# A two-layer graph attention kernel: values and their copy-out for two graphs at once, flips in halves, another order on every engine

## The chip, the cores and the metric

One core of one Trainium2 chip. The time is that of one execution on the device, in microseconds; before has 2339.82 us as the median of 3 runs (2336.93 to 2341.52).

## The reference

128 graphs of 128 nodes, 256 features, 8 heads of 32. Layer 0 is masked attention with a residual and a layernorm behind it; layer 1 is a pre-norm transformer block whose attention has a bias of 0.1 on edges.

```python
# layer 0
q, k, v = x @ Wq + bq, x @ Wk + bk, x @ Wv + bv          # split in 8 heads
scores = where(adj == 0, -inf, q k^T / sqrt(32))
y = softmax(scores) v @ Wo + bo + x
x = layernorm(y) * gamma + beta
# layer 1
n = layernorm(x) * ln1_g + ln1_b                          # q, k, v of n
bias = where(adj > 0, 0.1 * adj * adj, -inf)
x1 = x + softmax(q k^T / sqrt(32) + bias) v @ wo + bo
n2 = layernorm(x1) * ln2_g + ln2_b
out = x1 + gelu(n2 @ w1 + b1) @ w2 + b2
```

## The kernel before

Four graphs (G = 4) make one batch of 512 columns; there are NB = 32 batches. Each engine has a `body(i)`, a list of calls written out by hand, which is run for i from -1 to 34: unrolled at both ends, as a hardware loop for i from 5 to 30. `body(i)` works on batch i in layer 0 (called X), on batches i-1 and i-2 in layer 1 (Y) and on batches i-2 and i-3 in the MLP, so one turn carries four batches in different stages. `exists(b)` leaves out what falls off either end. The order of the calls is the order of execution on that engine; engines meet through semaphores alone.

Large products run in fp32r with both operands split in a high and a low part, three matmuls per chunk (`split_mm`, L414). `qkv` makes q and k as 128x512 products and v as 128x256 ones; `mlp_up` (8 parts of 6 matmuls of 512 columns) and `mlp_down` (4 parts of 24 of 256 columns) are the MLP, `out_proj` the product with Wo. All of them, and the transposes `flip_rows` (T1, T2: rows to columns ahead of layer 1's attention and of the MLP, L425), write one of three PSUM banks in turn. `JOBS` is the list of these jobs in PE's order; job n of the list uses bank n mod 3 and waits (`open_job`) until the job three places before has been read out.

Attention, per graph g of a batch, in PE's words: `scores` (L374, matmuls on 64 rows of the array, two at a time) into two banks `ps_s`; DVE adds the mask and takes the row extreme (`mask_scores`, L718, four heads per call); ACT exponentiates and sums (`exp`, L531); DVE inverts the sums (`recip`, L729); POOL scales (`normalise`, L863); PE transposes the probabilities (`flip`, L390, two times four heads into the banks `ps_t`); ACT and DVE each copy one of these banks to `pt` (`copy_pt`, L539 and L734); PE multiplies with v (`values`, L406: matmuls of 32 columns of the array, four at a time, into the bank `ps_o`, of which one graph uses the first half); ACT copies `ps_o` out as the high part (`out_hi`, L545) and DVE makes the low part (`out_lo`, L741). `pm` and `pt` hold two graphs, by g % 2. `values` waits for `out_lo` of the graph before, because there is one `ps_o`.

Other names: `x_hi` (L595) and `x_lo` (L754) split the next batch's x; `hi` (L585) and `lo` (L748) split what T1 and T2 transposed; `qk_hi_out` and `qk_lo` (L763, L767) do so for q and k, `v_out` (L774) copies v; `pad_k` (L871) is POOL's part of k; `mask0` (L691) turns the adjacency of a batch into layer 0's mask, `mask1` (L699, L702, L704) into layer 1's; `residual` is L786; `norm_stats` is L799 to L807 and ends with an addition of eps to the variance, from which POOL makes the root (`root`, L878), and `norm_rows` (L814) normalises; `scale_y0`, `shift_y0`, `add_bo0`, `add_bo1` and `add_b2` (L892) are whole-batch operations of POOL on 128x1024; `gelu` (L602, L608) runs on ACT and `split_h` (L916) on POOL.

## Time and profile before

| | us |
|---|---|
| median of 3 runs (lowest, highest) | 2339.82 (2336.93, 2341.52) |
| the profiled execution | 2341.47 |
| its span, first to last instruction | 2339.7 |
| busy: PE, DVE, ACT, POOL | 2217.5, 1867.4, 1848.4, 1619.8 |
| busy: weight loads (PEld, beside PE) | 1906.6 |

The span is told from the first to the last instruction of the program. Busy times are sums over the span; a matmul's end is modelled and matmuls overlap, so the starts of matmuls are what to read, and a busy PE is not one at its peak. A start-to-start time is what an instruction takes of its engine. Idle time "issue" has no releaser that the profile could name.

### The profile page before, as it was taken

What the parts mean: (1) busy time and instruction counts of PE and PEld (TensorE: products, weight loads), DVE (VectorE), ACT (ScalarE), POOL (GpSimd) and SP (SyncE); (2) the same over time, 40 slices, a digit from 0 to 9 for tenths busy, and PEclk for the clock granted to TensorE, in tenths of its full rate; (3) what the DMA queues carried; (4) which work ended last, traced back from release to release, by engine and by line L of the source; (5) the groups of instructions that cost most, each with busy time, mean ns of one, the idle gap of its engine ahead of it and who ended that gap; (6) DMA issues with size and microseconds to landing.
All of it is one profiled execution on the core that took longest, in us unless ns stands there. A gap on an engine that the chain in (4) does not pass through costs nothing.

```text
span 2339.7 us, 58882 instructions
## 1 busy us (share of the span) xinstructions
PE 2217.5 (95%) x19008; PEld 1906.6 (81%) x19008; DVE 1867.4 (80%) x7045; ACT 1848.4 (79%) x5902; POOL 1619.8 (69%) x1165
## 2 busy tenths in 40 slices
PE   6789999999999999999999999999999999999987
PEld 5678888888888888888888888888888888888776
DVE  5798888888888789887889888889888879888741
ACT  4678889878888888888888888888888978888862
POOL 2567787667777677777677777676778676778742
PEclk7899999999999999999999999999999999999998
DMA  4001101101100101100101110101110101100000
...
DMA packets 80767, 72.78 MB, mean 31 GB/s; under 512 B 3008, under 2 KB 72256, under 8 KB 80704
## 3 DMA queue, kind: packets, MB, share of 16 engines
...
## 4 chain that ended last, share of the span: by engine, by line
PE 89%; DVE 4%; issue 4%; POOL 2%; ACT 1%; DMA 0%; DVEq 0%; POOLq 0%; SPq 0%; ACTq 0%
PE ps_j L414 62%; PE ps_s L374 10%; PE ps_t L390 8%; PE ps_o L406 6%; PE ps_j L425 3%; DVE pm L718 1%; DVE actl L748 1%; POOL pm L863 1%; ACT pm L531 0%; POOL hl L916 0%; PE ps_o L344 0%; POOL kp1l L871 0%; DVE stats L799 0%; DMA pm<-in_wv 0%; ACT kp0h L573 0%
## 5 line engine op out<-in xcount | busy, mean ns | idle before, releaser
L531 ACT ACTIVATE pm<-pm,nmax 128x128 f32<-128x128 f32 x2048 | 795.6, 398 | 81.0 <-DVE nmax L718 76.7
L863 POOL TENSOR_TENSOR pm<-pm,rinv 128x512 f32<-128x512 f32 x512 | 544.3, 1081 | 431.9 <-DVE rinv L729 431.8
L718 DVE CUSTOM_DVE_ANT_0 pm<-ps_s,m 128x128 f32<-128x128 f32 x2048 | 464.7, 284 | 58.0 <-PE ps_s L374 49.1
L531 ACT ACTIVATION_READ_ACCUMULATOR pm<-pm,nmax 128x1 f32 x2048 | 400.8, 196 | 0.0
L916 POOL TENSOR_TENSOR hl<-hf,hh 128x512 fp32r<-128x512 f32 x256 | 343.2, 1344 | 40.7 <-ACT hf L608 28.8
L390 PE MATMUL ps_t<-ident,pm 128*128 128x128 f32 x2048 | 275.7, 278 | 21.5 <-POOL pm L863 21.2
L414 PE MATMUL ps_j<-w2h,hh 128*128 128x256 f32 x1024 | 292.3, 285 | 2.8 <-POOL hl L916 2.8
L414 PE MATMUL ps_j<-w2h,hl 128*128 128x256 f32 x1024 | 288.3, 282 | 0.0
L414 PE MATMUL ps_j<-w2l,hh 128*128 128x256 f32 x1024 | 288.3, 282 | 0.0
L545 ACT ACTIVATE oth<-ps_o 128x256 fp32r<-128x256 f32 x256 | 98.8, 386 | 225.4 <-PE ps_o L406 225.2
L390 PEld LDWEIGHTS ps_t<-ident,pm 128*128 128x128 f32 x2048 | 231.3, 142 | 42.8 <-POOL pm L863 30.8
L741 DVE TENSOR_TENSOR otl<-ps_o,oth 128x256 fp32r<-128x256 f32 x256 | 107.3, 419 | 155.9 <-ACT oth L545 155.8
L414 PE MATMUL ps_j<-acth,w1h 128*128 128x512 f32 x512 | 212.3, 415 | 10.8 <-DVE actl L748 6.6
L602 ACT ACTIVATE hh<-ps_j,b 128x512 fp32r<-128x512 f32 x256 | 176.8, 691 | 49.8 <-PE ps_j L414 34.7
L406 PE MATMUL ps_o<-pt,v 128*32 128x128 f32 x4096 | 166.6, 281 | 49.4 <-issue 45.0
L414 PE MATMUL ps_j<-acth,w1l 128*128 128x512 f32 x512 | 206.6, 404 | 0.0
L414 PE MATMUL ps_j<-actl,w1h 128*128 128x512 f32 x512 | 206.3, 403 | 0.0
L414 PEld LDWEIGHTS ps_j<-w2h,hh 128*128 128x128 f32 x1024 | 194.3, 190 | 8.2 <-POOL hl L916 3.2
L414 PEld LDWEIGHTS ps_j<-w2l,hh 128*128 128x128 f32 x1024 | 194.5, 190 | 0.0
L414 PEld LDWEIGHTS ps_j<-w2h,hl 128*128 128x128 f32 x1024 | 194.2, 190 | 0.0
L754 DVE TENSOR_TENSOR actl<-xTr,acth 128x512 fp32r<-128x512 f32 x64 | 77.6, 1252 | 140.8 <-ACT acth L595 140.7
L871 POOL TENSOR_TENSOR kp1l<-hf,pair 128x1024 fp32r<-128x1024 f32 x64 | 121.2, 1894 | 84.4 <-DVE hf L767 84.4
...
## 6 DMA issues: line engine op xcount, KB each, us to landing
...
```

The source lines that it names most:

```text
L374: last = mm(ps_s[c][:, pair_of].rearrange("p (h n) -> p h n", h=2), q[l][hq][rows, k, gs], kp[l][hk][rows, k, :, gs], start=(t == 0), stop ...
L390: last = nc.tensor.transpose(ps_t[c][:, j * N:(j + 1) * N], pm[:, g % 2, c * HC + j, :], ident[:, :])
L406: last = mm(ps_o[j * HD:(j + 1) * HD, (h // HC) * N:(h // HC + 1) * N], v[l][:, g, h * HD:(h + 1) * HD], pt[:, g % 2, place(h), :], start= ...
L414: last = mm(out, pick(parts[a], c), wpick(wparts[b], c), start=(n == 0), stop=(n == len(terms) - 1))
L531: last = nc.scalar.activation(pm[:, g % 2, h, :], pm[:, g % 2, h, :], ACT.Exp, bias=nmax[:, g % 2, h:h + 1], scale=-1.0, accum_out=rsum[:, ...
L545: nc.scalar.activation(ot[0][:, :, g * N:(g + 1) * N], ps_o[:, 0:C * N].rearrange("p (c q) -> p c q", c=C), ACT.Copy).then_inc(ot_hi[l], 1)
L602: nc.scalar.activation(hh[0][:, m, :], src[:, :], ACT.Gelu, bias=b1[:, m:m + 1])\
L718: last = nc.vector.tensor_tensor_reduce(out=pm[:, g % 2, h, :], in0=ps_s[c][:, j * N:(j + 1) * N], in1=m[:, g, :], scale=1.0, scalar=3e38, ...
L741: tt(ot[1][:, :, cols_g], ps_o[:, 0:C * N].rearrange("p (c q) -> p c q", c=C), ot[0][:, :, cols_g].bitcast(F32), ALU.subtract).then_inc(ot ...
L863: tt(pm[:, g % 2, hs, :], pm[:, g % 2, hs, :], rinv[:, g % 2, hs].rearrange("p (h a) -> p h a", a=1).to_broadcast([P, HC, N]), ALU.mult).t ...
L871: tt(kp[l][1][:, c, :, :], hf[:, c:c + 1, :].to_broadcast([P, 2, T]), pair[:, :].rearrange("p (o a) -> p o a", a=1).to_broadcast([P, 2, T] ...
L916: tt(hh[1][:, m, :], hf[:, m % 2, :], hh[0][:, m, :].bitcast(F32), ALU.subtract).then_inc(h_lo, 1)
```

## The change

- `values(l, b, half)` does two graphs (half 0 is graphs 0 and 1) in one call: 2 x 8 heads into the whole of `ps_o`, with one wait for the `out_lo` of the half before and one signal at its end. Within it, each graph waits for its own two copies.
- `out_hi` and `out_lo` copy 512 columns at once, once per half; their semaphores count halves, and `out_proj` waits for its half.
- `flip(l, b, g, c)` does one half (four heads), so the two halves stand apart in PE's order where the order wants it.
- JOBS and the bodies of PE, ACT, DVE and POOL have another order; the bodies also begin at another point of the turn. On DVE `mask0` stands between the two masks of Y's graph 2 (before: ahead of `copy_pt` of X's graph 3), and `norm_rows` 2 behind the masks of X's graph 3 and `qk_lo(Y, 3)` (before: ahead of them). On PE `mlp_down` 0 stands before the values of Y's graph 0 and both parts of T2 behind the last flip of X's graph 2.
- SyncE's body is the same. The number of matmuls, exponentials, masks and normalisations is the same.

The removed lines of the bodies stand in the listing above and are left out here.

```diff
--- before.py
+++ after.py
@@ -31,11 +31,11 @@
 
 
 JOBS = [
+    ("QKV1", 3, 2), ("QKV1", 4, 2), ("QKV1", 5, 2), ("T2", 0, 3), ("T2", 1, 3), ("MLP1", 0, 3), ("MLP1", 1, 3),
+    ("MLP1", 2, 3), ("MLP1", 3, 3), ("MLP1", 4, 3), ("MLP1", 5, 3), ("MLP1", 6, 3), ("MLP1", 7, 3), ("WO0", 0, 1),
+    ("WO0", 1, 1), ("QKV0", 0, 0), ("QKV0", 1, 0), ("QKV0", 2, 0), ("QKV0", 3, 0), ("MLP2", 0, 3), ("QKV0", 4, 0),
+    ("QKV0", 5, 0), ("MLP2", 1, 3), ("T1", 0, 1), ("T1", 1, 1), ("WO1", 0, 2), ("WO1", 1, 2), ("QKV1", 0, 1),
+    ("QKV1", 1, 1), ("QKV1", 2, 1),
 ]
 BANKS = 3
 FIRST, LAST = -1, NB - 1 + 3
@@ -74,13 +74,13 @@
     return b * G + g
 
 
-def earlier(l, b, g, k):
+def earlier(l, b, g, k, n=G):
 
 
     while True:
         g -= k
         while g < 0:
-            g += G
+            g += n
             l, b = (0, b + 1) if l == 1 else (1, b - 2)
         if exists(b):
             return l, b, g
@@ -379,32 +379,31 @@
                     if isinstance(b, int) and l == 0 and b == 0 and g == 0:
                         second_products()
 
-            def flip(l, b, g):
-                if exists(b):
-                    before = earlier(l, b, g, 1)
-                    for c in (0, 1):
-                        pe.wait_ge(norm_done[l], 2 * slot(b, g) + c + 1)
-                        if before:
-                            pe.wait_ge((pt_a, pt_b)[c][before[0]], slot(*before[1:]) + 1)
-                        for j in range(HC):
-                            last = nc.tensor.transpose(ps_t[c][:, j * N:(j + 1) * N],
-                                                       pm[:, g % 2, c * HC + j, :], ident[:, :])
-                        last.then_inc(pt_full[l], 1)
-
-            def values(l, b, g):
-                if exists(b):
-                    n = slot(b, g)
-                    if g == 0:
-                        taken(pe, b, f"QKV{l}", 5)
-                    need(pe, pt_a[l], n + 1)
-                    need(pe, pt_b[l], n + 1)
+            def flip(l, b, g, c):
+                if exists(b):
+                    pe.wait_ge(norm_done[l], 2 * slot(b, g) + c + 1)
                     before = earlier(l, b, g, 1)
                     if before:
-                        pe.wait_ge(ot_lo[before[0]], slot(*before[1:]) + 1)
-                    for h in range(H):
-                        j = h % HC
-                        last = mm(ps_o[j * HD:(j + 1) * HD, (h // HC) * N:(h // HC + 1) * N],
-                                  v[l][:, g, h * HD:(h + 1) * HD], pt[:, g % 2, place(h), :], start=True, stop=True)
+                        pe.wait_ge((pt_a, pt_b)[c][before[0]], slot(*before[1:]) + 1)
+                    for j in range(HC):
+                        last = nc.tensor.transpose(ps_t[c][:, j * N:(j + 1) * N],
+                                                   pm[:, g % 2, c * HC + j, :], ident[:, :])
+                    last.then_inc(pt_full[l], 1)
+
+            def values(l, b, half):
+                if exists(b):
+                    if half == 0:
+                        taken(pe, b, f"QKV{l}", 5)
+                    before = earlier(l, b, half, 1, 2)
+                    if before:
+                        pe.wait_ge(ot_lo[before[0]], 2 * before[1] + before[2] + 1)
+                    for g in (2 * half, 2 * half + 1):
+                        pe.wait_ge(pt_a[l], slot(b, g) + 1)
+                        pe.wait_ge(pt_b[l], slot(b, g) + 1)
+                        for h in range(H):
+                            j, at = h % HC, (h // HC) * 2 * N + g % 2 * N
+                            last = mm(ps_o[j * HD:(j + 1) * HD, at:at + N],
+                                      v[l][:, g, h * HD:(h + 1) * HD], pt[:, g % 2, place(h), :], start=True, stop=True)
                     last.then_inc(pv_done[l], 1)
 
             def split_mm(out, parts, wparts, pick, wpick, chunks):
@@ -430,7 +429,7 @@
                 if exists(b):
                     if l == 0 and j == 0 and isinstance(b, int) and b == 0:
                         pe.wait_ge(lo_made, 2 * C + 2)
-                    pe.wait_ge(ot_lo[l], slot(b, 2 * j + 1) + 1)
+                    pe.wait_ge(ot_lo[l], 2 * b + j + 1)
                     out = open_job(b, f"WO{l}", j)
                     for g in (2 * j, 2 * j + 1):
                         last = split_mm(out[:, (g % 2) * D:(g % 2 + 1) * D], ot, wo[l],
@@ -479,17 +478,19 @@
                         full(last, "MLP2", g // 2)
 
             def body(i):
...
+                flip(X, i - 1, 1, 1); qkv(Y, i - 2, 3); scores(X, i - 1, 3); values(X, i - 1, 0); qkv(Y, i - 2, 4)
+                qkv(Y, i - 2, 5); flip(X, i - 1, 2, 0); flip(X, i - 1, 2, 1); flip_rows("T2", i - 3, 0)
+                flip_rows("T2", i - 3, 1); scores(Y, i - 2, 0); flip(X, i - 1, 3, 0); mlp_up(i - 3, 0)
+                mlp_up(i - 3, 1); flip(X, i - 1, 3, 1); scores(Y, i - 2, 1); values(X, i - 1, 1); mlp_up(i - 3, 2)
+                mlp_up(i - 3, 3); mlp_up(i - 3, 4); mlp_up(i - 3, 5); mlp_up(i - 3, 6); mlp_up(i - 3, 7)
+                out_proj(X, i - 1, 0); out_proj(X, i - 1, 1); flip(Y, i - 2, 0, 0); flip(Y, i - 2, 0, 1); qkv(X, i, 0)
+                qkv(X, i, 1); qkv(X, i, 2); scores(Y, i - 2, 2); qkv(X, i, 3); mlp_down(i - 3, 0); qkv(X, i, 4)
+                flip(Y, i - 2, 1, 0); flip(Y, i - 2, 1, 1); scores(Y, i - 2, 3); values(Y, i - 2, 0)
+                mlp_down(i - 3, 1); qkv(X, i, 5); flip(Y, i - 2, 2, 0); mlp_down(i - 3, 2); flip(Y, i - 2, 2, 1)
+                scores(X, i, 0); flip(Y, i - 2, 3, 0); mlp_down(i - 3, 3); flip(Y, i - 2, 3, 1)
+                flip_rows("T1", i - 1, 0); flip_rows("T1", i - 1, 1); scores(X, i, 1); values(Y, i - 2, 1)
+                out_proj(Y, i - 2, 0); flip(X, i, 0, 0); flip(X, i, 0, 1); scores(X, i, 2); out_proj(Y, i - 2, 1)
+                qkv(Y, i - 1, 0); qkv(Y, i - 1, 1); qkv(Y, i - 1, 2); flip(X, i, 1, 0)
 
             iterate(pe, body, {FIRST: first_weights})
 
@@ -539,11 +540,11 @@
                     nc.scalar.activation(pt[:, g % 2, 0:HC, :], ps_t[0][:, :].rearrange("p (h q) -> p h q", h=HC),
                                          ACT.Copy).then_inc(pt_a[l], 1)
 
-            def out_hi(l, b, g):
-                if exists(b):
-                    sc.wait_ge(pv_done[l], slot(b, g) + 1)
-                    nc.scalar.activation(ot[0][:, :, g * N:(g + 1) * N],
-                                         ps_o[:, 0:C * N].rearrange("p (c q) -> p c q", c=C),
+            def out_hi(l, b, half):
+                if exists(b):
+                    sc.wait_ge(pv_done[l], 2 * b + half + 1)
+                    nc.scalar.activation(ot[0][:, :, 2 * half * N:2 * (half + 1) * N],
+                                         ps_o[:, :].rearrange("p (c t) -> p c t", c=C),
                                          ACT.Copy).then_inc(ot_hi[l], 1)
 
             def hf_free(user, b, c):
@@ -609,18 +610,16 @@
                       .then_inc(free_of("MLP1", m), 1)
 
             def body(i):
...
+                gelu(i - 3, 1); gelu(i - 3, 2); gelu(i - 3, 3); gelu(i - 3, 4); gelu(i - 3, 5); out_hi(X, i - 1, 1)
+                gelu(i - 3, 6); x_hi(i, 0); x_hi(i, 1); gelu(i - 3, 7); exp(Y, i - 2, 1, 0); qk_hi_out(X, i, 0)
+                qk_hi_out(X, i, 1); exp(Y, i - 2, 1, 1); qk_hi_out(X, i, 2); copy_pt(Y, i - 2, 0); qk_hi_out(X, i, 3)
+                exp(Y, i - 2, 2, 0); copy_pt(Y, i - 2, 1); exp(Y, i - 2, 2, 1); exp(Y, i - 2, 3, 0)
+                exp(Y, i - 2, 3, 1); out_hi(Y, i - 2, 0); copy_pt(Y, i - 2, 2); copy_pt(Y, i - 2, 3); exp(X, i, 0, 0)
+                exp(X, i, 0, 1); hi("T1", i - 1, 0); hi("T1", i - 1, 1); out_hi(Y, i - 2, 1); exp(X, i, 1, 0)
+                copy_pt(X, i, 0); exp(X, i, 1, 1); exp(X, i, 2, 0); qk_hi_out(Y, i - 1, 0); exp(X, i, 2, 1)
+                qk_hi_out(Y, i - 1, 1); qk_hi_out(Y, i - 1, 2); copy_pt(X, i, 1); qk_hi_out(Y, i - 1, 3)
+                exp(X, i, 3, 0); exp(X, i, 3, 1); copy_pt(X, i, 2); hi("T2", i - 2, 0); hi("T2", i - 2, 1)
+                out_hi(X, i, 0); copy_pt(X, i, 3); exp(Y, i - 1, 0, 0); exp(Y, i - 1, 0, 1); gelu(i - 2, 0)
 
             iterate(sc, body, {FIRST: before_first})
 
@@ -734,12 +733,12 @@
                     nc.vector.tensor_copy(pt[:, g % 2, HC:H, :], ps_t[1][:, :].rearrange("p (h q) -> p h q", h=HC))\
                       .then_inc(pt_b[l], 1)
 
-            def out_lo(l, b, g):
-                if exists(b):
-                    dve.wait_ge(ot_hi[l], slot(b, g) + 1)
-                    cols_g = slice(g * N, (g + 1) * N)
-                    tt(ot[1][:, :, cols_g], ps_o[:, 0:C * N].rearrange("p (c q) -> p c q", c=C),
-                       ot[0][:, :, cols_g].bitcast(F32), ALU.subtract).then_inc(ot_lo[l], 1)
+            def out_lo(l, b, half):
+                if exists(b):
+                    dve.wait_ge(ot_hi[l], 2 * b + half + 1)
+                    cols_h = slice(2 * half * N, 2 * (half + 1) * N)
+                    tt(ot[1][:, :, cols_h], ps_o[:, :].rearrange("p (c t) -> p c t", c=C),
+                       ot[0][:, :, cols_h].bitcast(F32), ALU.subtract).then_inc(ot_lo[l], 1)
 
             def lo(name, b, c):
                 if exists(b):
@@ -816,23 +815,22 @@
                     last.then_inc(xhat_done[k], 1)
 
             def body(i):
...
+                v_out(X, i, 0); copy_pt(Y, i - 2, 1); mask_scores(Y, i - 2, 3, 0); mask_scores(Y, i - 2, 3, 1)
+                recip(Y, i - 2, 2); norm_stats(1, i - 1); residual("MLP2", i - 3, 0); recip(Y, i - 2, 3); mask1(i - 1)
+                norm_rows(1, i - 1); mask_scores(X, i, 0, 0); copy_pt(Y, i - 2, 2); mask_scores(X, i, 0, 1)
+                v_out(X, i, 1); out_lo(Y, i - 2, 0); copy_pt(Y, i - 2, 3); recip(X, i, 0); residual("MLP2", i - 3, 1)
+                mask_scores(X, i, 1, 0); lo("T1", i - 1, 0); mask_scores(X, i, 1, 1); out_lo(Y, i - 2, 1)
+                lo("T1", i - 1, 1); copy_pt(X, i, 0); mask_scores(X, i, 2, 0); residual("WO1", i - 2, 0)
+                recip(X, i, 1); mask_scores(X, i, 2, 1); residual("WO1", i - 2, 1); qk_lo(Y, i - 1, 0)
+                norm_stats(2, i - 2); recip(X, i, 2); copy_pt(X, i, 1); qk_lo(Y, i - 1, 1); qk_lo(Y, i - 1, 2)
+                mask_scores(X, i, 3, 0); mask_scores(X, i, 3, 1); qk_lo(Y, i - 1, 3); norm_rows(2, i - 2)
+                v_out(Y, i - 1, 0); recip(X, i, 3); v_out(Y, i - 1, 1); lo("T2", i - 2, 0); lo("T2", i - 2, 1)
+                mask_scores(Y, i - 1, 0, 0); copy_pt(X, i, 2); mask_scores(Y, i - 1, 0, 1); out_lo(X, i, 0)
+                copy_pt(X, i, 3); mask_scores(Y, i - 1, 1, 0); recip(Y, i - 1, 0); out_lo(X, i, 1)
+                mask_scores(Y, i - 1, 1, 1); x_lo(i + 1, 0); x_lo(i + 1, 1); residual("WO0", i, 0)
+                residual("WO0", i, 1); norm_stats(0, i); copy_pt(Y, i - 1, 0); qk_lo(X, i + 1, 0); qk_lo(X, i + 1, 1)
+                recip(Y, i - 1, 1); norm_rows(0, i); qk_lo(X, i + 1, 2); mask_scores(Y, i - 1, 2, 0); mask0(i + 1)
+                mask_scores(Y, i - 1, 2, 1); qk_lo(X, i + 1, 3)
 
             iterate(dve, body, {FIRST: first_weights})
 
@@ -917,14 +915,14 @@
                        ALU.subtract).then_inc(h_lo, 1)
 
             def body(i):
...
+                normalise(Y, i - 2, 2, 0); normalise(Y, i - 2, 2, 1); pad_k(X, i, 3); root(1, i - 1)
+                normalise(Y, i - 2, 3, 0); normalise(Y, i - 2, 3, 1); normalise(X, i, 0, 0); normalise(X, i, 0, 1)
+                add_bo0(i); normalise(X, i, 1, 0); normalise(X, i, 1, 1); normalise(X, i, 2, 0); normalise(X, i, 2, 1)
+                root(2, i - 2); pad_k(Y, i - 1, 2); pad_k(Y, i - 1, 3); normalise(X, i, 3, 0); normalise(X, i, 3, 1)
+                add_b2(i - 2); add_bo1(i - 1); normalise(Y, i - 1, 0, 0); split_h(i - 2, 0); split_h(i - 2, 1)
+                split_h(i - 2, 2); split_h(i - 2, 3); split_h(i - 2, 4); split_h(i - 2, 5); normalise(Y, i - 1, 0, 1)
+                split_h(i - 2, 6); split_h(i - 2, 7); root(0, i); normalise(Y, i - 1, 1, 0); normalise(Y, i - 1, 1, 1)
+                scale_y0(i); shift_y0(i); pad_k(X, i + 1, 2)
 
             iterate(pool, body, {})
 
```

## Rows read from the trace of the kernel before

**Rows 1.** The page, parts 1 and 4: busy time, chain that ended last.
```profile
PE 2217.5 (95%) x19008; PEld 1906.6 (81%) x19008; DVE 1867.4 (80%) x7045; ACT 1848.4 (79%) x5902; POOL 1619.8 (69%) x1165
...
PE 89%; DVE 4%; issue 4%; POOL 2%; ACT 1%; DMA 0%; DVEq 0%; POOLq 0%; SPq 0%; ACTq 0%
```

**Rows 2.** Stretches: length, busy us of PE, weight load, DVE, ACT, POOL; clock, DMA.
```profile
236.40:2189.20 1952.80, 1903.27 (x16576) 1640.47 (x16577) 1622.86 (x6133) 1611.99 (x5153) 1418.86 (x1009) 1.00 0.10 30
...
1283.20:1352.75 69.55, 67.72 (x593) 58.39 (x593) 58.03 (x222) 57.58 (x186) 50.70 (x37) 1.00 0.10 30
...
1073.10:1144.15 71.05, 69.26 (x592) 59.51 (x592) 57.98 (x220) 57.55 (x185) 50.64 (x37) 0.98 0.10 30
```

**Rows 3.** Timeline of PE: start, length, engine, line, operation, count, [idle before].
```profile
1352.74 0.49 PE L414 MATMUL ps_j<-acth,w1h 128*128 128x512 f32 x1 [0.26 <-DVE actl L748]
...
1355.03 0.28 PE L374 MATMUL ps_s<-kp1l,q1h 64*128 64x256 f32 x2
...
1356.88 0.64 PE L406 MATMUL ps_o<-pt,v 128*32 128x128 f32 x16 [1.57 <-issue]
```

**Rows 4.** Waits of PE in the whole span: us in total, times, longest.
```profile
PE ps_o L406 <- issue: 45.0, 28, 2.6
...
PE ps_j L414 <- DVE actl L748: 6.6, 26, 0.3
```

**Rows 5.** Timeline of DVE and POOL, same turn.
```profile
1353.70 2.48 DVE L691 TENSOR_SCALAR m<-m 128x512 f32<-128x512 int32 x1
1356.10 0.68 DVE L734 COPY pt<-ps_t 128x512 f32<-128x512 f32 x1
...
1353.50 2.39 POOL L892 TENSOR_TENSOR x<-x,b 128x1024 f32<-128x1024 f32 x1
```

**Rows 6.** All of line L691: shortest, median, longest ns.
```profile
L691 DVE TENSOR_SCALAR m<-m x32: 417/2465/2660, 10.2 to 2120.7; 128x512 f32<-128x512 int32 x32
```

**Rows 7.** Timeline of PE around the values of Y's graph 0.
```profile
1380.82 0.28 PE L374 MATMUL ps_s<-kp1l,q1h 64*128 64x256 f32 x2
1381.03 0.64 PE L406 MATMUL ps_o<-pt,v 128*32 128x128 f32 x16
1381.60 0.39 PE L414 MATMUL ps_j<-wqkv0h,acth 128*128 128x256 f32 x1
1381.83 0.28 PE L414 MATMUL ps_j<-wqkv0l,acth 128*128 128x256 f32 x1
1381.94 0.28 PE L414 MATMUL ps_j<-wqkv0h,actl 128*128 128x256 f32 x1
```

**Rows 8.** Groups by line and form: count, busy us, mean ns, idle before.
```profile
L545 ACT ACTIVATE oth<-ps_o 128x256 fp32r<-128x256 f32 x256 | 98.8, 386 | 225.4 <-PE ps_o L406 225.2
...
L741 DVE TENSOR_TENSOR otl<-ps_o,oth 128x256 fp32r<-128x256 f32 x256 | 107.3, 419 | 155.9 <-ACT oth L545 155.8
...
L406 PE MATMUL ps_o<-pt,v 128*32 128x128 f32 x4096 | 166.6, 281 | 49.4 <-issue 45.0 <-ACT pt L539 3.0 <-DVE otl L741 1.3
...
L871 POOL TENSOR_TENSOR kp1l<-hf,pair 128x1024 fp32r<-128x1024 f32 x64 | 121.2, 1894 | 84.4 <-DVE hf L767 84.4
```

**Rows 9.** Timeline of DVE, from x_lo on.
```profile
1368.28 2.42 DVE L754 TENSOR_TENSOR actl<-xTr,acth 128x512 fp32r<-128x512 f32 x2 [4.89 <-ACT acth L595]
...
1382.15 0.74 DVE L767 SCALAR_TENSOR_TENSOR hf<-ps_j,bk,hf 128x512 f32<-128x512 f32 x1
...
1410.81 2.48 DVE L814 TENSOR_SCALAR r<-x,mv,rstd 128x256 f32<-128x256 f32 x4
...
1421.56 0.69 DVE L748 TENSOR_TENSOR actl<-ps_j,acth 128x512 fp32r<-128x512 f32 x1
```

**Rows 10.** Timeline of PE and ACT, end of the turn.
```profile
1413.47 0.65 PE L406 MATMUL ps_o<-pt,v 128*32 128x128 f32 x16
...
1419.86 0.60 ACT L585 ACTIVATE acth<-ps_j 128x512 fp32r<-128x512 f32 x1
...
1422.38 0.49 PE L414 MATMUL ps_j<-acth,w1h 128*128 128x512 f32 x1 [0.26 <-DVE actl L748]
```

48 lines of the change are left out of this document (removed), and 5 rows, old and new, of the table JOBS.

## The prediction

> **What bounds the kernel now.** I read the page first. TensorE (PE) is busy for 2217.5 us of the 2339.7 us span and 89% of the chain that ended last lies on it; VectorE (DVE) and ScalarE (ACT) are near 80%, GpSimd (POOL) 69% [rows 1]. Then I cut the span into stretches [rows 2]. From 236.40 to 2189.20 us the program runs 28 equal turns of its pipeline: 1952.80 us, 69.74 us a turn, PE idle for 49.5 us in all. All that lies before and behind it together is 387 us with 314 us of busy PE. So the case is decided by one turn times 28. An undisturbed turn is 69.55 us with 67.72 us of busy PE [rows 2]; the 1.82 us of idle are two gaps, seen in all but a few turns [rows 4]. I number times within a turn from the first matmul of the MLP's first product ("up 0").
>
> Gap one, 1.57 us, stands before the values product of the layer 0's last graph; the profile calls it issue [rows 3]. DVE's timeline names the cause [rows 5]: its copy of the transposed probabilities (L734) ended at 1356.78 and PE went on at 1356.88. That copy was queued behind the adjacency mask (L691), which held DVE for 2.48 us. L691 can take 0.417 us [rows 6]; it took 2.48 because it ended 0.29 us after POOL's 2.39 us addition at L892, which had started 0.2 us earlier [rows 5]. So such a DVE operation with all operands in SBUF waits for the running POOL one. Gap two, 0.26 us, is before up 0: it waits for DVE's low part of T2, chunk 1 (L748), in 26 turns [rows 3, 4].
>
> [...]
>
> **The change part by part, per turn.**
> (a) Values for two graphs at once. PE issues the same matmuls. A group of 16 (L406) takes 0.57 us from its start to that of the next group, 0.64 to its last end [rows 7]; with 0.28 us for one matmul [rows 8] its four waves (four column groups at a time) start about 0.11 us apart, 0.44 in all, so 0.13 is overhead. The last scores matmul before it hands over after 0.21 us and the first L414 matmul behind it after 0.23, where 0.12 is the pitch of matmuls of one kind [rows 7]. So each passage between full-array matmuls, 64-row scores and 32-column values costs 0.09 us to leave, then about 0.11 in front of a full-array group and 0.02 of a values group. Reading the body of before, 8 groups of scores and 8 of values lie among 10 full-array stretches: 26 passages a turn. In the new one 8, 4 and 8: 20. Six exits x 0.09, two entries x 0.11, four x 0.02: 0.84; I take 0.8. A flip cut in two adds a passage only where a half stands alone between other kinds, and none does: I cost it at nothing. PE's work becomes 67.72 - 0.8 = 66.9 us. [...]
> (b) Copy-out for two graphs. ACT: eight copies of 385 ns become four of 512 columns, nearest a 512-column one at 0.60 us (L585); 3.1 - 2.4 = 0.7 us. DVE: eight of 419 ns become four of 0.69 (L748); 0.6 us [rows 8 to 10]. Neither engine is PE's bound on average, so alone this gives nothing; it lowers what stands in DVE's queue.
> (c) New order: mask0 leaves its place before copy_pt(X, 3) and goes between the two masks of Y's graph 2, so gap one goes: -1.57. What is late next? I laid DVE's new queue out with the start-to-start times of before. It has no pause from x_lo to the copy of Y's graph 1. x_lo starts 14.8 us after up 0 (15.54 before [rows 3, 9], less 1.57 of gap one, plus 0.44 + 0.44 for half a flip and a values group that now come earlier). From x_lo to the end of Y's copy 1 were 13.95 us (1368.28 to 0.08 us past 1382.15, where the next instruction starts [rows 9]). Into this stretch come qk_lo(X, 3), 0.74 less 0.08 of overlap [rows 9], and mask0: 0.4 us if POOL is idle, 2.4 if it must sit out a whole POOL operation; scale_y0 (128x1024 as L892, 2.39 us [rows 5]) will then run and be half through, so I take 1.5. Normalising rows (norm_rows 0) now meets two POOL operations instead of one, which may add 0 to 0.5; I take 0.5. Copy 1 ends at 31.4 us (29.8 to 32.3).
> (d) The added wait. values(Y, half 0) does graphs 0 and 1 in one go, so its second graph needs that copy, which before was not asked for until 9 us later. PE gets there at: 28.29 us in before (up 0 at 1352.74 to the values at 1381.03 [rows 3, 7]), - 1.57, + 0.44 + 0.44, + 2.85 for the 24 matmuls of mlp_down(0) now ahead, at 0.12, + 0.45 for graph 0's half = 30.9. So a stall of 0.65 us (0 to 1.5). Behind it on PE are mlp_down(1), qkv(X, 5) and the flips; POOL and ACT wait for none of it.
> (e) From there PE runs on without a pause in my layout to the end of scores(X, 3): before 32.44 us (1381.03 to 1413.47 [rows 7, 10]), - 2.85, - 0.44 for a group already done, - 0.4 for three passages fewer: 28.7 us, so 60.3. The new bank neighbours (MLP2 1 behind MLP2 0, T1 1 behind QKV0 5) ask for residual and v_out; both end 0.5 us or more ahead. I cost them at nothing; without that cover each us of DVE lateness there is one of PE.
> (f) The T2 corner. norm_rows 2 now stands behind both masks of X's graph 3 and qk_lo(Y, 3), and T2's flips behind it. After the scores end: 0.25 to DVE (as in before, 0.17 of wait and the tail of a matmul), two masks 1.7, qk_lo 0.7, norm_rows 2.9 (2.48 measured; pad_k of 1.89 us starts at the same moment on POOL, so 2.4 to 3.3), v_out for the bank of T2 1 0.6, its four transposes and their latency 1.0, hi 0.6, lo 0.7, to PE 0.13 [rows 8 to 10]: 8.6 us (8.1 to 9.0). PE's own work there is 8.91 - 0.26 [rows 10] - 0.9 - 0.4 = 7.35, so a stall of 1.2 us (0.75 to 1.65) in place of 0.26.
> Sum: 31.5 + 28.7 + 8.6 = 68.8 us a turn, against 69.55; or, the other way round, 66.9 + 0.65 + 1.2. Gained 1.82 + 0.8, given back 1.9: 0.75 a turn, 28 turns, 21 us. The lower clock behind gap one may go (0 to 6 us; 3). The turns of filling and draining keep their order: 4 x 0.8 = 3, less nothing. The profiled execution was 2341.47 us, so 2341.5 - 27 = 2314.5; it is 1.65 above the median of the runs, so 2313.
>
> **Rivals.**
> 1. DVE and POOL collide fully (slower). Place: mask0 and norm_rows in the DVE stretch before Y's copy 1, and norm_rows 2 before T2. For it: the median of L691 is 2465 ns against 417 free [rows 6], and a place beside scale_y0 and shift_y0 offers two such holds. Against it: before, that hold lay on PE's path too. Price: stalls of 1.5 and 1.65 plus 0.2 at up 3, as gelu 0 starts later: turn 66.9 + 3.35 = 70.2, +0.65 x 28 = 18, less 3 + 1.65: 2355. It decides as soon as all new stalls exceed 1.82 + 0.8 = 2.6 us a turn. [...]
> 2. No new stall at all: DVE's waits are shorter than my layout, turn 66.9. For it: PE has no gap in before other than the two, although DVE was as full. Against: DVE then has 57.4 us of work in 66.9, and the copy must come 9 us sooner. 2341.5 - 74 - 5.5 - 3 - 1.65 = 2257.
> 3. The stalls only move: new ones of 2.5 to 2.8 us; nothing measurable, 2335 to 2344. The removed gap is real, the order that removes it makes DVE late elsewhere.
> That the change doesn't do what it says is no rival: the same matmuls, and the diff shows the halves.
>
> **Chances.** Forecast (stalls 1.0 to 2.5 us, 2284 to 2335): 0.50. Rival 1: 0.22. Rival 2 with all that ends below 2284: 0.15. Rival 3: 0.13. About 0.2% (4.7 us) is what a measurement of this kernel can tell from no change. Faster 0.65, same 0.13, slower 0.22. The range 2276 to 2353 leaves out most of rival 2 and the top of rival 1; the forecast's own range is 2284 to 2335.
>
> **What would show it.** The gap before the last X values must be gone from every turn (if not, (c) is wrong). PE should show per turn one gap within the values of Y's half 0, released by DVE L734, and gaps at T2 and up 0, released by DVE L814, L774 or L748. PE's busy time should fall by some 24 us in all (30 x 0.8); if it doesn't, (a) is wrong. L691 should be about 1.5 us; 2.4 speaks for rival 1, 0.4 for rival 2. Copies at L545 and L741 should number 128 each, near 590 and 680 ns. Low clock behind gap one should be gone if the gap made it. The prediction fails if a wait that I laid at nothing (the banks in (e), gelu 0 before up 3, ACT's exponentials before recip X3) is late.

## The result, and the profile after

The changed kernel takes 2317.1 us (median of 4 runs, 2316.15 to 2319.07), the kernel before 2340.4 in the same comparison: ratio 0.9904, 95% interval 0.9887 to 0.9921. It is faster by 23 us, where 27 were forecast (2313). Kernels that ran on different chips are compared here by their ratios as well, since the kernel before took 2336.9 to 2343.4 us from chip to chip. The first part of its page (profiled execution 2317.78 us, span 2315.7) answers to [rows 1]; of part 3 one line is shown:

```profile
PE 2207.6 (95%) x19008; PEld 1909.2 (82%) x19008; DVE 1842.6 (80%) x6917; ACT 1843.7 (80%) x5774; POOL 1614.1 (70%) x1165
...
q14 instruction: 153, 1.25, 0.2%
```

PE's busy time fell by 9.9 us only and still fills 95% of the span. DVE and ACT lost 128 instructions each. The third line counts the fetches of instructions by DMA (packets, MB); in before it reads 29. It becomes important below.

The stretches answer to [rows 2]: the 28 turns, and one of them (length, busy us of PE, weight load, DVE, ACT, POOL; clock, DMA):

```profile
236.40:2170.00 1933.60, 1896.11 (x16584) 1645.44 (x16584) 1604.69 (x6030) 1609.21 (x5043) 1415.23 (x1010) 1.00 0.10 31
1338.60:1407.57 68.97, 67.64 (x593) 58.73 (x593) 57.28 (x216) 57.41 (x180) 50.51 (x36) 1.00 0.10 31
```

The long stretch divided by 28 is 69.06 us, but its bounds are not quite at an up 0: from the up 0 at 236.9 to that at 2169.1 the 28 turns take 1932.2 us, 69.01 each. A turn thus went from 69.74 to 69.01 us, 20.6 of the 24 us of span; the rest lies in filling and draining. The mean of 69.74 in before contains four turns of 71.1 us that hold a stretch of 3.4 us at the low clock (granted clock 0.50, where it is 1.00 otherwise), each 1.5 us longer than the turns beside it. So some 6 of the 20.6 us are the low clock's, which these turns of the changed kernel do not have. PE's timeline in this turn shows the two new places where it stands still, in the middle of the double values group and before T2:

```profile
1371.94 0.64 PE L405 MATMUL ps_o<-pt,v 128*32 128x128 f32 x16
1373.15 0.64 PE L405 MATMUL ps_o<-pt,v 128*32 128x128 f32 x16 [0.57 <-DVE pt L733]
...
1407.57 1.18 PE L424 MATMUL ps_j<-ident,r 128*128 128x128 f32 x8 [0.71 <-DVE r L813]
```

The same in PE's waits over the whole span (us, times, longest), which answer to [rows 4]:

```profile
PE ps_j L424 <- DVE r L813: 31.5, 32, 7.1
...
PE ps_o L405 <- DVE pt L733: 16.5, 30, 0.8
```

The 45.0 us of gap one are gone. The row for L424 holds one wait of 7.1 us from the filling turns.

**A second way to count.** The ends of matmuls in a profile are modelled, so a gap shows too short and a busy time too long: the wait before T2 reads 0.71 in the row above and is 0.88 by the starts. I therefore counted from the starts alone, over the 17 or 18 turns between 600 and 1900 us. "Turn" is the mean distance of up 0 to the next up 0. "Waits" is all distance between neighbouring matmuls beyond the usual pitch of their kinds, and "work" is the rest. What a matmul loses at the low clock also falls under waits. All kernels of this study by this count, in us a turn, with the passages between matmul kinds:

| kernel | time | turn | passages | work | waits |
|---|---|---|---|---|---|
| before | 2340 | 69.75 | 26 | 67.44 | 2.31 |
| changed | 2317.1 | 69.01 | 20 | 66.77 | 2.23 |
| e1 mask0 alone, on before | 2298.9 | 68.28 | 26 | 67.46 | 0.81 |
| e2 mask0 ahead of x_lo | 2353.4 | 70.38 | 20 | 66.75 | 3.63 |
| e3 norm_rows 2 earlier | 2393.4 | 71.62 | 20 | 66.79 | 4.83 |
| e4 halves alone, on before | 2353.2 | 70.11 | 23 | 67.15 | 2.96 |
| e5 three passages more | 2326.4 | 69.34 | 23 | 67.29 | 2.05 |
| e7 mask0 in DVE's pause | 2315.6 | 69.09 | 20 | 66.74 | 2.35 |
| e9 e4 with mask0 in the pause | 2321.2 | 69.10 | 23 | 67.39 | 1.71 |
| e8 e7, DVE's loop shifted | 2296.0 | 68.27 | 20 | 66.81 | 1.46 |
| e10 changed, DVE's loop shifted | 2309.3 | 68.74 | 20 | 66.80 | 1.95 |
| e11 before, DVE's loop shifted | 2353.4 | 70.20 | 26 | 67.44 | 2.76 |
| e12 e8, T2 by groups | 2293.5 | 68.18 | 20 | 66.75 | 1.43 |

The change thus gained 0.67 us a turn of work, and its new waits are as large as the old ones: of the 2.31 in before, 0.18 is the low clock of two of the 17 turns, and its other 15 turns (69.57 us long) have 2.13, 0.1 less than the changed kernel. In e3, too, a part of the waits is the low clock. Differences of up to 0.2 us in the work column mean little (e4 and e9 have the same matmuls in the same order and differ by 0.24). The changed kernel's 2.23 are 0.88 before T2, 0.84 in the values, 0.29 before qkv(X, 0) and 0.23 before up 0.

### The profile page after: what moved, and what is told of

The parts are those of the page before. It is cut to its first block, busy times and chain, and to the rows that moved or that the text cites. A ratio compares the mean times of both kernels' runs of the same rounds, so it can differ in the third digit from the quotient of the medians.

```text
span 2315.7 us, 58990 instructions
## 1 busy us (share of the span) xinstructions
PE 2207.6 (95%) x19008; PEld 1909.2 (82%) x19008; DVE 1842.6 (80%) x6917; ACT 1843.7 (80%) x5774; POOL 1614.1 (70%) x1165
## 3 DMA queue, kind: packets, MB, share of 16 engines
q14 instruction: 153, 1.25, 0.2%
## 4 chain that ended last, share of the span: by engine, by line
PE 77%; DVE 12%; issue 5%; ACT 2%; POOL 2%; DMA 1%; DVEq 0%; SPq 0%; POOLq 0%; ACTq 0%
PE ps_j L413 54%; PE ps_s L374 9%; PE ps_t L389 8%; DVE r L813 4%; PE ps_o L405 4%; DVE pm L717 3%; PE ps_j L424 3%; DVE hf L766 1%; ACT pm L532 1%; DVE xy L813 1%; DVE pt L733 1%; POOL pm L861 1%; DVE nmax L717 0%; DMA out<-x 0%; POOL hl L914 0%
## 5 line engine op out<-in xcount | busy, mean ns | idle before, releaser
L861 POOL TENSOR_TENSOR pm<-pm,rinv 128x512 f32<-128x512 f32 x512 | 534.9, 1063 | 387.1 <-DVE rinv L728 387.1
L532 ACT ACTIVATION_READ_ACCUMULATOR pm<-pm,nmax 128x1 f32 x2048 | 385.8, 188 | 0.0
L914 POOL TENSOR_TENSOR hl<-hf,hh 128x512 fp32r<-128x512 f32 x256 | 349.8, 1399 | 8.3 <-ACT hf L609 7.6
L389 PE MATMUL ps_t<-ident,pm 128*128 128x128 f32 x2048 | 291.2, 278 | 19.5 <-POOL pm L861 16.6
L540 ACT ACTIVATE pt<-ps_t 128x512 f32<-128x512 f32 x256 | 152.4, 596 | 194.0 <-PE ps_t L389 193.9
L740 DVE TENSOR_TENSOR otl<-ps_o,oth 128x512 fp32r<-128x512 f32 x128 | 87.6, 684 | 225.9 <-ACT oth L546 225.9
L733 DVE COPY pt<-ps_t 128x512 f32<-128x512 f32 x256 | 175.2, 684 | 46.7 <-PE ps_t L389 45.2
L876 POOL TENSOR_TENSOR rstd<-veps,power 128x4 f32<-128x4 f32 x96 | 111.8, 1164 | 113.0 <-DVE veps L806 112.8
L609 ACT ACTIVATE hf<-ps_j,b 128x512 f32<-128x512 f32 x256 | 178.6, 698 | 0.0
```

The lines of the kernel that those rows point to most:

```text
L389: last = nc.tensor.transpose(ps_t[c][:, j * N:(j + 1) * N], pm[:, g % 2, c * HC + j, :], ident[:, :])
L532: last = nc.scalar.activation(pm[:, g % 2, h, :], pm[:, g % 2, h, :], ACT.Exp, bias=nmax[:, g % 2, h:h + 1], scale=-1.0, accum_out=rsum[:, ...
L540: nc.scalar.activation(pt[:, g % 2, 0:HC, :], ps_t[0][:, :].rearrange("p (h q) -> p h q", h=HC), ACT.Copy).then_inc(pt_a[l], 1)
L609: nc.scalar.activation(hf[:, m % 2, :], src[:, :], ACT.Gelu, bias=b1[:, m:m + 1])\
L733: nc.vector.tensor_copy(pt[:, g % 2, HC:H, :], ps_t[1][:, :].rearrange("p (h q) -> p h q", h=HC))\
L861: tt(pm[:, g % 2, hs, :], pm[:, g % 2, hs, :], rinv[:, g % 2, hs].rearrange("p (h a) -> p h a", a=1).to_broadcast([P, HC, N]), ALU.mult).t ...
```

## The experiments

Each name below is a label of the table. "Before" ran on the same chip beside each of them; the ratios are to it.

**What is the mask worth alone (e1, e2)?** e1 is the kernel before with one edit on DVE:

```diff
-                out_lo(X, i - 1, 2); mask0(i); copy_pt(X, i - 1, 3)
+                out_lo(X, i - 1, 2); copy_pt(X, i - 1, 3)
-                out_lo(X, i - 1, 3); mask_scores(Y, i - 2, 1, 1)
+                out_lo(X, i - 1, 3); mask_scores(Y, i - 2, 1, 1); mask0(i)
```

> The kernel before with one call moved: mask0(i) leaves its place ahead of copy_pt(X, i - 1, 3) on DVE and goes behind mask_scores(Y, i - 2, 1, 1), where DVE has a pause of 4.9 us. Nothing is left out. My theory (gap one was mask0's wait for POOL in front of the copy, and PE alone bounds the rest): the 1.57 us gap goes from every turn, the turn falls from 69.53 to about 67.9, and the low clock behind the gap goes too: 28 x 1.8 = 50 us, about 2290. Rival (the gap comes from the single ps_o and the out_hi/out_lo round trip, so only values by halves can remove it): no change, 2340. Second rival (what is late next takes its place, as in the changed kernel): 2305 to 2335.

2298.9 us, ratio 0.9827 (0.9806 to 0.9849). This one move is worth 42 us, nearly twice what the whole change brings. It is 9 us above the 2290 that I gave. Gap one is gone and only 0.31 us, before qkv(X, 0), took its place; of the old waits up 0's 0.50 is left. The low clock is gone between 140 and 2160 us, about 6 of the 42 us. L691 in e1 (shortest, median, longest ns), against [rows 6]:

```profile
L691 DVE TENSOR_SCALAR m<-m x32: 416/421/1159, 10.0 to 2086.2; 128x512 f32<-128x512 int32 x32
```

In its new place it costs 0.42 us instead of 2.47. POOL is not idle there: in every turn the mask starts just as one `split_h` ends (0.07 us later) and the next one starts, so it falls between two POOL operations instead of behind the start of one. How much of the gain comes from the shorter mask and how much from its no longer standing ahead of the copy, e1 does not separate. e2 makes the matching move in the changed kernel:

```diff
-                ... mask_scores(Y, i - 1, 2, 0); mask0(i + 1)
+                ... mask_scores(Y, i - 1, 2, 0)
-                mask_scores(Y, i - 1, 1, 1); x_lo(i + 1, 0); ...
+                mask_scores(Y, i - 1, 1, 1); mask0(i + 1); x_lo(i + 1, 0); ...
```

> The changed kernel with mask0(i + 1) moved from between the masks of Y's graph 2 to ahead of x_lo(i + 1, 0), the start of the stretch in which DVE has no pause. Nothing is left out. My theory (the gap of 0.5 to 0.8 us within the values of Y's half 0 comes from DVE's queue, and 1.35 us of that queue is mask0 sitting out scale_y0): if mask0 then finds room in DVE's pause of some 7 us, the gap goes and the turn falls from 69.0 to about 68.3, 20 us less than the changed kernel, about 2297. If it only moves to the front of the same queue (the pause lies before out_lo(X, 1), not behind it) it still costs DVE 0.4 to 1.7 us ahead of x_lo: no change or up to 10 us more. Rival (PE is bound elsewhere, the gap is filled by another): same as the changed kernel.

2353.4 us, ratio 1.0054 (1.0035 to 1.0074): 36 us worse than the changed kernel. Both of my ranges end below it. The mask takes 1.06 to 1.09 us there, started 0.26 us behind a POOL operation, and the wait before qkv(X, 0), which needs x_lo, grew from 0.29 to 1.68 us. But the copy for the values came no earlier relative to PE: that wait stayed at 0.84. I had expected the mask's time to be saved there. It was not, and at this point I did not know where it went.

**The T2 corner (e3).** norm_rows 2 moves ahead of both masks of X's graph 3 and of qk_lo(Y, 3):

```diff
-                mask_scores(X, i, 3, 0); mask_scores(X, i, 3, 1); qk_lo(Y, i - 1, 3); norm_rows(2, i - 2)
+                norm_rows(2, i - 2); mask_scores(X, i, 3, 0); mask_scores(X, i, 3, 1); qk_lo(Y, i - 1, 3)
```

> The changed kernel with norm_rows(2) moved back ahead of the masks of X's graph 3 on DVE. Nothing is left out. My theory (the 0.71 us gap before T2 and what is hidden before up 0, some 1.1 us together, come from norm_rows 2 standing behind two masks and qk_lo): both shrink, but the masks, exponentials and normalise of X's graph 3 get 2.4 us later and flip(X, 3, 0) may wait: turn 68.2 to 68.8, 5 to 22 us less than the changed kernel, about 2303. Rival (the corner is bound by the chain of X's graph 3 and not by T2): slower than the changed kernel, 2325 or more.

2393.4 us, ratio 1.0228 (1.0209 to 1.0247). DVE and PE in one turn:

```profile
1300.90 2.95 DVE L813 TENSOR_SCALAR r<-x,mv,rstd 128x256 f32<-128x256 f32 x4 [1.07 <-POOL rstd L876]
...
1305.45 0.74 DVE L766 SCALAR_TENSOR_TENSOR hf<-ps_j,bk,hf 128x512 f32<-128x512 f32 x1
...
1306.26 1.25 PE L424 MATMUL ps_j<-ident,r 128*128 128x128 f32 x8 [1.24 <-DVE hf L766]
...
1308.31 0.58 PE L374 MATMUL ps_s<-kp1h,q1h 64*128 64x256 f32 x2 [0.81 <-POOL kp1l L869]
```

DVE stood 1.07 us for the root from POOL and then normalised until 1303.85, with the masks queued behind it, whose scores PE had ended by 1300.1. T2 then waited for its bank, which qk_lo(Y, 3) (L766) frees, and the scores of Y's graph 0 for the padded k made from it. I had hoped for 2303; the rival (2325 or more) held. So of these two orders of the corner the changed kernel's is the better one, with its wait of 0.88 us. The granted clock also fell to 0.50 for 3.4 us in most of the turns; its mean over 400 to 2000 us is 0.98. But the loss does not hang on it: the few turns without it are 70.8 us long, still 1.8 more than in the changed kernel.

**The halves alone (e4, e9).** e4 is the kernel before with values and copy-outs by halves and mask0 where it was; the two copy-outs of a half become one, at one of their two places.

> The kernel before with the values, out_hi and out_lo of the changed kernel (two graphs at once) and every other call in the order of before; the halves stand at the last place that the transposes allow (each half directly ahead of the flip that reuses its buffer, or where its second graph stood). Nothing is left out. mask0 stays in its place. My theory (halves save PE some passages between kinds of matmuls, 0.6 us a turn, and do nothing for the gap, which is mask0's): gap of 1.5 us stays, turn about 68.9 to 69.1, 12 to 20 us less than before, about 2324. Rival (halves are what removed the gap): 2290. Second rival (halves alone make a later start of the copies and a new stall): 2340 or more.

2353.2 us, ratio 1.0057 (1.0038 to 1.0076). Work fell by 0.29 us for three passages (26 to 23), but the waits rose: its largest are

```profile
PE ps_j L414 <- DVE actl L748: 31.1, 26, 1.2
...
PE ps_t L390 <- ACT pt L539: 12.5, 30, 0.4
PE ps_o L406 <- DVE pt L734: 11.4, 30, 0.9
```

Up 0 waits 1.44 us instead of 0.50. The copy-out of twice the length does stand ahead of T2's low part now, but it explains little of this: from the first transpose of T2 to up 0 are 4.51 us in before (1417.87 to 1422.38) and 4.61 in e4 (1144.13 to 1148.74). PE in before, which answers to [rows 10]:

```profile
1417.87 0.60 PE L425 MATMUL ps_j<-ident,r 128*128 128x128 f32 x4
1418.39 0.64 PE L406 MATMUL ps_o<-pt,v 128*32 128x128 f32 x16
```

and in e4:

```profile
1144.13 1.04 PE L425 MATMUL ps_j<-ident,r 128*128 128x128 f32 x8
...
1148.74 0.49 PE L414 MATMUL ps_j<-acth,w1h 128*128 128x512 f32 x1 [1.20 <-DVE actl L748]
```

What changed is PE's own work in that stretch. In before two values groups, 0.57 us each, stood between T2 and up 0; e4 has them elsewhere, so its own work there is 1.3 us less (2.7 against 4.0) and it comes to the same wait sooner. Gap one, which I had expected to stay, is down to 0.6 us, but 0.49 before a flip and 0.42 in `mlp_down` are new. My second rival held in its number (2340 or more), and only in part in its mechanism. e9 adds to e4 the move of mask0, and T2's copies ahead of the copy-outs on ACT and DVE:

> The kernel before with values, out_hi and out_lo by halves, mask0 in DVE's pause behind mask_scores(Y, i - 2, 1, 1), and the two copies around T2 put right: lo(T2, 0) and lo(T2, 1) ahead of out_lo(X, 0) on DVE, copy_pt(X, 2) ahead of hi(T2, 0) and out_hi(X, 0) behind hi(T2, 1) on ACT. Nothing is left out. Theory: PE's work is 67.15 us a turn (23 passages), waits are 0.8 us as with mask0 moved alone, turn about 67.9 to 68.1, 2288 to 2296, a little faster than mask0 moved alone (2299). Rival (halves bring a wait of their own, ACT or DVE at T2 or at the second half, that eats the passages saved): 2300 to 2315.

2321.2 us, ratio 0.9933 (0.9912 to 0.9953): 22 us slower than e1 (25 by the ratios), which has the mask at the same place in the list and no halves, and above both of my ranges. So the halves, placed like this, cost more in waits (1.71 against 0.81) than they bring in work. Not all of that is their own: the mask takes 1.33 us here, since it starts 0.24 us behind a `split_h` and sits it out, where in e1 it takes 0.42, and the wait behind x_lo is 0.73 against 0.31. "Alone this gives nothing" in (b) was too kind.

**What is a passage worth (e5)?** In the changed kernel the second half of X's values is cut into its two graphs with full-array products between: 

```diff
-                ... values(X, i - 1, 1); mlp_up(i - 3, 2)
-                mlp_up(i - 3, 3); ...
+                ... mlp_up(i - 3, 2); values(X, i - 1, 1, 0)
+                mlp_up(i - 3, 3); values(X, i - 1, 1, 1); ...
```

> The changed kernel with the values of X's second half issued in two pieces, one behind mlp_up(2) and one behind mlp_up(3), with one signal at the end as now: the same matmuls, three more passages between kinds of matmuls a turn (23 for 20), waits and data as they are. Nothing is left out. Theory (a passage costs PE 0.11 us, and PE's matmuls ahead of x_hi lie on the chain that sets the turn): +0.33 us a turn, 28 turns, about 9 us, 2326. With my first price of 0.14 and 0.31 for a piece: 14 us, 2331. Rival (passages are hidden, the gain of the change is only moved waits): 2317, no change.

2326.4 us, ratio 0.9952 (0.9933 to 0.9971), 9.3 us more than the changed kernel (11 by the ratios). Work rose by 0.52 us in a turn and the waits fell by 0.18. The net is the 0.33 that I gave, but the agreement is luck: I had 0.33 of work and no change in the waits.

**Where does DVE lose the time (e7)?** DVE has a pause of 7 us before out_lo(X, i, 1). e7 puts mask0 there, where POOL has nothing to do when it starts:

```diff
-                ... mask_scores(Y, i - 1, 2, 0); mask0(i + 1)
+                ... mask_scores(Y, i - 1, 2, 0)
-                ... recip(Y, i - 1, 0); out_lo(X, i, 1)
+                ... recip(Y, i - 1, 0); mask0(i + 1); out_lo(X, i, 1)
```

> The changed kernel with mask0(i + 1) in DVE's real pause, ahead of out_lo(X, i, 1), where the trace shows 7.4 us of idle DVE. Nothing is left out. My theory (1.35 us of DVE's queue ahead of copy_pt(Y, 1) is mask0): the wait of 0.84 us a turn within Y's first values goes, no other grows, turn 69.0 to about 68.2, 22 us less than the changed kernel, about 2295. Rival (that wait is DVE's queue as a whole and mask0's share is taken up by other waits): 2310 to 2320.

2315.6 us, ratio 0.9905 (0.9886 to 0.9924): nothing gained (my rival's 2310 to 2320), although the mask now takes 0.37 us and lies in a pause, and 1.35 us were taken out of the queue before Y's copy 1. DVE's timeline shows where they are:

```profile
1160.30 0.74 DVE L766 SCALAR_TENSOR_TENSOR hf<-ps_j,bk,hf 128x512 f32<-128x512 f32 x1
1162.42 0.69 DVE L773 COPY v<-ps_j 128x512 f32<-128x512 f32 x1 [1.38 <-issue]
1163.03 0.68 DVE L733 COPY pt<-ps_t 128x512 f32<-128x512 f32 x1
```

A new pause of 1.38 us, with no releaser. The data of that copy were ready: the last matmul of qkv(X, 4) started at 1160.67 and takes 0.28. In the changed kernel the same copy starts at 1371.71, 0.13 us behind its forerunner, and PE's data are as long ready. The copy is the first instruction of DVE's loop. The records of the loop's own instructions (line of the `Fori`; x, ns, first and last start in us) in the changed kernel, at its turn's boundary:

```profile
L225 DVEq COMPARE_BRANCH  x1: 68/68/68, 1368.8 to 1368.8; - x1
L225 DVEq FUSED_REGOPS  x1: 63/63/63, 1371.6 to 1371.6; - x1
```

and in the kernel before:

```profile
L225 DVEq COMPARE_BRANCH  x1: 56/56/56, 1348.7 to 1348.7; - x1
L225 DVEq FUSED_REGOPS  x1: 74/74/74, 1349.0 to 1349.0; - x1
```

From the branch to the first instruction of the next pass: 0.28 us in before, 2.8 in the changed kernel and in e7, in every turn (2.78 to 3.13; in before 0.28 to 0.33). ACT, POOL and PE need 0.25 to 0.27 in most turns of either. The DMA rows of one turn hold, for the changed kernel,

```profile
q14 instruction: 5, 0.04, 0.2%
```

```diff
             def first_weights():
+                for n in range(40):
+                    nc.vector.memset(spare[:, n:n + 1], 0.0)
                 dve.wait_ge(qkv_loaded[0], 48)
```

> The changed kernel with the first layer's mask in VectorE's pause (as in e7) and 40 one-column fills of an unused tile ahead of VectorE's first load wait, which only move the loop's place in VectorE's code. In e7 the branch at the end of VectorE's loop stood 2.8 us before the first instruction of the next pass, and four or five instruction fetches of 8 KB came in each pass; in the kernel before the same branch took 0.28 us and there were no such fetches. [...] Rival (the pause is a wait for TensorE, and the fetches come with the code's length): 2314 to 2317, as e7.

> The changed kernel, with only the 40 fills ahead of VectorE's loop. Theory: the refetch was hidden behind 2.8 us of queued work but for 0.12 to 0.41 us in a pass, so 28 times 0.17 us, some 5 us, come back: 2312 us (2310 to 2315), and the branch takes 0.3 us. Rival: 2317, with the branch at 2.8 us.

> [...] Theory: its branch goes from 0.28 to 2.8 us and about 4 instruction fetches come in each pass; 0.7 us of work is queued behind the branch and VectorE then has 0.4 us of pause, so 1.5 to 2 us of delay are left, of which 0.5 to 1.7 us a pass reach TensorE: 2355 to 2388 us. Rival (fetches come with something else in the code of the changed kernel): 2340, as before.

e8: 2296.0 us, ratio 0.9804 (0.9787 to 0.9822), 20 us less than e7 (24 by the ratios) and within the 2287 to 2300 that I gave. e10: 2309.3 us (2308.3 to 2310.9), ratio 0.9864 (0.9846 to 0.9882); 40 instructions that do nothing made the changed kernel 8 us faster (9 by the ratios), a little more than the 5 that I gave. e11, with 76 fills on the kernel before: 2353.4 us, ratio 1.0055 (1.0035 to 1.0075), slower, just short of the range that I gave. The fetches on the page of e8, and its branch:

```profile
q14 instruction: 28, 0.23, 0.0%
```

```profile
L226 DVEq COMPARE_BRANCH  x1: 56/56/56, 1288.6 to 1288.6; - x1
L226 DVEq FUSED_REGOPS  x1: 63/63/63, 1288.9 to 1288.9; - x1
```

The same of e11, with DVE's timeline at the start of the pass:

```profile
q14 instruction: 155, 1.27, 0.2%
```

```profile
L226 DVEq COMPARE_BRANCH  x1: 68/68/68, 1287.5 to 1287.5; - x1
L226 DVEq FUSED_REGOPS  x1: 74/74/74, 1290.6 to 1290.6; - x1
```

```profile
1290.73 0.42 DVE L744 TENSOR_TENSOR otl<-ps_o,oth 128x256 fp32r<-128x256 f32 x1 [2.50 <-issue]
```

This settles that the loop's place decides: fills of the same kind remove the fetches from one kernel and bring them into the other, and the time follows. In e11 the mask, pushed back by the pause, even misses POOL's operation (0.42 us), and the kernel is slower all the same. In e8 the values' wait is gone (0.87 to 0); in e10 it is 0.56, the part that mask0's place in that queue makes. What is not settled is which places bring the fetches. Counted in DVE's records from the start of the program (to within one), the loop begins at instruction 983 (e4, e9), 996 (before, e1) or 1102 (e8, e10, e12) where it is not fetched, and at 1062 (changed, e2, e3, e5, e7) or 1072 (e11) where it is. Between branch and next instruction the first group takes 0.28 to 0.34 us in every pass and the second 2.78 to 3.13. How much code is fetched at a time and how much of it stays, no run shows; my forecasts for e8 and e11 rested on a guess at both. Nor do the runs show why a pass fetches five packets of 8 KB.

**T2 by groups (e12).** What is left in e8 is 0.87 us before T2. Its norm_rows 2 takes 2.95 us: three steps of 0.4 and one of 1.99, which sits out a GpSimd product (pad_k) that had started just before it. e12 signals each of the four steps; each of the first four transposes waits for its own.

```diff
                     for g in range(G):
+                        if c == 0 and k == 2:
+                            pe.wait_ge(xhat_done[k], slot(b, g) + 1)
```

> The kernel of e8, with the four steps of norm_rows(2) each signalled by itself and TensorE's first four transposes of T2 each waiting for its own step (GpSimd's add_b2 for the last). In e8 the four steps take 0.41, 1.99, 0.40 and 0.40 us, the second beside a GpSimd product of 1.99 us, and TensorE waits 0.87 us for the last. Theory (T2 is limited by the last of the four steps alone): the first two transposes run during the steps left, the wait falls by 0.3 us a turn, 28 times 0.3 are 8 us: 2288 us (2285 to 2292). Rival (the waits only move to the copies behind T2, as actl to up 0): 2294 to 2297.

2293.5 us, ratio 0.9805 (0.9789 to 0.9822); from e8 by the ratios it can't be told apart, and it lies just below the rival's 2294 to 2297. The turn fell by 0.09 us, where I had given 0.3. The transposes do start earlier, and then wait for their second bank:

```profile
1188.25 1.13 PE L427 MATMUL ps_j<-ident,r 128*128 128x128 f32 x4
1189.64 0.66 PE L427 MATMUL ps_j<-ident,r 128*128 128x128 f32 x4 [0.27 <-DVE v L778]
```

The rival's mechanism held: v_out (L778), queued behind norm_rows on DVE, frees that bank. e8 and e12 are the fastest kernels of this study, with e1 close behind: its turn is 68.28 us against 68.27 in e8, and the intervals of their ratios overlap. So halves and the new order, with the mask out of the way and without the fetches, come out even with the mask's move alone.

## Why the prediction was right, and where it was not

(a) Passages. The count 26 to 20 was right. Work fell by 67.44 - 66.77 = 0.67 us, against 0.8: 0.11 us a passage where I had 0.14. e4 gives 0.29 / 3 = 0.10. e9, with the same 23 passages, gives only 0.07 / 3 = 0.02, and e5 gives 0.52 / 3 = 0.17 for its three, of which the extra start of a values group in two pieces is a part. So 0.1 us a passage is an order of size and no price. The busy time of the page fell by 9.9 us and not by 24. As I read it, waits of 0.2 to 0.3 us hide in modelled ends (up 0's 0.50 in before shows as 0.26); in any case that test was badly chosen.

(b) Copy-outs: 128 each, 591 and 684 ns, as laid out. But "alone this gives nothing" was wrong in sign: by e4 and e9 the halves cost waits in the order of before. In e4 most of that at up 0 comes not from the longer copy but from the values groups that no longer fill PE's time behind T2.

(c) Gap one is gone in every turn. DVE's layout by hand held closely in the turn with up 0 at 1341.26: x_lo at +14.71 us (14.8 said), copy 1 ended at +31.74 (31.4), mask0 1.35 us (1.5). The timeline of DVE and POOL, against [rows 5], shows half a hold by POOL, as estimated:

```profile
1367.38 2.41 POOL L903 TENSOR_TENSOR y<-xy,gamma 128x1024 f32<-128x1024 f32 x1 [0.55 <-DVE xy L813]
...
1368.72 1.35 DVE L690 TENSOR_SCALAR m<-m 128x512 f32<-128x512 int32 x1
...
1369.87 2.45 POOL L908 TENSOR_TENSOR y<-y,beta 128x1024 f32<-128x1024 f32 x1
```

L690 ended 0.28 us behind the end of L903 and did not wait for L908, so it collided with one operation, not two. The layout had no pause of DVE from x_lo to copy 1; there are two, 0.33 us for the sums from ACT before `recip` and 0.13 at the loop's first instruction, and the stretch took 17.03 us where 16.6 were laid out.

(d) The added wait was 0.84 us against 0.65 (0 to 1.5). Of the 0.65, the layout gave 31.4 - 30.9 = 0.5; the rest, the way from DVE to PE (measured 0.15, from 1373.00 to 1373.15), it did not name. By e10, 0.28 of it is the refetch of DVE's code, which no step of mine had; the rest, 0.56, is the queue that I had laid out. That the size came out right is partly luck.

(e) 28.71 us measured, 28.7 said; the banks cost nothing there. But the layout let PE run without a wait from up 0 to the values, and 0.29 us stand before qkv(X, 0), behind x_lo. This wait I had left out. As I read it, it costs nothing by itself: the end of the stretch is set by DVE's copy 1, at +31.74 us, and PE would only have waited longer there.

(f) 8.37 us from the end of the scores to up 0, against 8.6; norm_rows 2 took 2.96 (2.9). The waits there are 0.88 + 0.23 = 1.11, against 1.2.

The sum: work 66.77 (66.9 said), waits 2.23 (1.85 said), turn 69.01 (68.8 said). The step that was mis-sized is the first one, from up 0 to the values' second graph: 31.9 us (1341.26 to 1373.15) where 31.5 were laid out, against 0.2 less in (f). The turn came out 0.21 too long, 5.9 us in 28. The low clock gave 2.5 of them back. No run shows the 3 us that the sum has for it; what the runs show are its four drops in before, 3.4 us each at a granted clock of 0.50 between 400 and 2000 us, and none in the changed kernel, worth 28 x (69.74 - 69.55) = 5.5, the figure that rival 2 has. That leaves 3.4 us, about the 3.3 by which the profiled execution (2317.8) missed 2314.5. The median lies 0.7 us below the profiled execution and not 1.65, so the forecast was too low by 4.1.

**The rivals.** Full collision of DVE and POOL did not come at mask0 (1.35, not 2.4) but did come in norm_rows 2, where it was in the sum already. "No new stall" is what e1 nearly is: with gap one gone and no other edit the waits are 0.81 us. It did not hold for the change, because the double group asks for a copy that was not needed until 9 us later. "The stalls only move" is literally what happened to the waits (2.13 in an undisturbed turn of before, 2.23 now), and only the work and the clock were gained; I had counted the gap's removal as the main gain. What I did not ask was which part of the change removes gap one, and whether the rest of it is needed. e1 answers: the mask's move alone, 42 us. The halves with their new order bring 0.67 us of work and give it back in waits: all of it in e8 (1.46 against 0.81), and more in the changed kernel, where the mask's place and the refetch add 0.8.
